# Self-attention: the order of the engines' work on a chunk, and where the residual and the row statistics are formed

**Profile.** The page is one execution under the profiler, slowest core; times in us unless marked ns, Lnnn a source line. Parts: engine busy times, 40 slices in busy tenths (PEclk is TensorE's granted clock), DMA queues, the critical chain, the costliest instruction groups (busy, mean ns, idle before and its releaser), DMA issues. The chain is left out here.

```text
span 1653.1 us, 55403 instructions
## 1 busy us (share of the span) xinstructions
PE 1449.0 (88%) x24409; PEld 1001.8 (61%) x24409; DVE 1063.6 (64%) x1699; ACT 904.2 (55%) x1206; POOL 835.6 (51%) x555
## 2 busy tenths in 40 slices
PE   4789999999999999999999999999986786748508
PEld 2357777777677777777777776777763454424207
DVE  7756666666666666666666666666546455585984
ACT  1445666556666556565665555666654554324752
POOL 5567666555666665556666555666502665210000
PEclk9899999999999999999999999999997897668859
DMA  5553344445334444443454454334304220010001
GB/s 167 129 146 103 102 117 126 114 114 140 104 102 110 119 124 118 131 112 103 104 125 122 111 144 109 102 103 121 86 21 131 53 52 14 1 39 0 1 0 52
DMA packets 90494, 155.96 MB, mean 94 GB/s; under 512 B 16704, under 2 KB 55496, under 8 KB 90256
## 3 DMA queue, kind: packets, MB, share of 16 engines
q1 hardware_dynamic: 88256, 150.92, 35.0%
q10 hardware_dynamic: 2000, 1.51, 0.3%
HBM read 60.95 MB, written 2.20 MB: 38 GB/s over the span
## 5 line engine op out<-in xcount | busy, mean ns | idle before, releaser
L638 DVE TENSOR_REDUCE MXP<-W_PS 128x1 f32<-128x512 f32 x768 | 499.1, 687 | 283.7 <-PE W_PS L450 283.7
L534 ACT ACTIVATE PR<-S_PS 128x1024 f32<-128x1024 f32 (+1 forms) x416 | 424.6, 1022 | 259.3 <-PE S_PS L398 251.3
L344 POOL TENSOR_TENSOR K_HI<-K,MCOL 128x512 f16<-128x512 f32 (+1 forms) x224 | 219.1, 978 | 426.0 <-ACT K L542 424.8
L346 POOL TENSOR_TENSOR K_LO<-K,K_HI 128x512 f16<-128x512 f32 (+1 forms) x224 | 291.8, 1303 | 17.6
L450 PE MATMUL W_PS<-STK,QS 105*128 105x512 f16 (+1 forms) x1024 | 269.8, 335 | 9.0 <-POOL STK L371 4.8
L398 PE MATMUL S_PS<-QS,STK 105*128 105x128 f16 (+1 forms) x3328 | 256.1, 220 | 1.0 <-DVE QS L652 1.0
L413 PEld LDWEIGHTS O_PS<-PR,V 128*17 128x17 f32 x13312 | 191.2, 98 | 79.3 <-issue 59.5
L413 PE MATMUL O_PS<-PR,V 128*17 128x64 f32 x13312 | 231.7, 220 | 7.5 <-ACT PR L534 7.2
L433 PE MATMUL W_PS<-WV_HI,CTX_HI 128*128 128x256 f16 (+1 forms) x832 | 228.3, 274 | 1.6 <-DVE WV_LO L611 1.4
L398 PEld LDWEIGHTS S_PS<-QS,STK 105*128 105x128 f16 (+1 forms) x3328 | 201.3, 99 | 44.4 <-DVE QS L652 1.1
L433 PE MATMUL W_PS<-WV_HI,CTX_LO 128*128 128x256 f16 (+1 forms) x832 | 227.8, 274 | 0.0
(11 more groups left out here) (248 smaller groups left out, 1639.8 us busy)
## 6 DMA issues: line engine op xcount, KB each, us to landing
CTX<-in_ctx_t SPq DMA_DIRECT2D x64, 800.5 KB, 6.0
STK<-K_HI SPq DMA_DIRECT2D x256, 128.0 KB, 2.5
STK<-K_HI SPq DMA_DIRECT2D x256, 72.1 KB, 2.1
STK<-K_LO SPq DMA_DIRECT2D x128, 128.0 KB, 2.7
STK<-K_LO SPq DMA_DIRECT2D x128, 72.1 KB, 2.1
QSTK<-STK SPq DMA_DIRECT2D x12, 192.0 KB
SQS<-QK_HI SPq DMA_DIRECT2D x32, 64.0 KB, 2.2
X<-in_x SPq DMA_DIRECT2D x1, 1536.0 KB, 15.7
```

What stands on the lines that cost most here:

```text
L344: pool.tensor_tensor(K_HI[:, m, lo:hi], k32, zero, ALU.add).then_inc(k_hi, 1)
L346: pool.tensor_tensor(K_LO[:, m, lo:hi], k32, K_HI[:, m, lo:hi], ALU.subtract).then_inc(k_lo, 1)
L534: nc.scalar.activation(PR[0:m, par, :], S_PS[par][0:m, :], ACT.Exp).then_inc(p_sb, 1)
L638: dve.tensor_reduce(MXP[:, j, at:at + 1], bank[:, :], AX.X, ALU.max).then_inc(mx_done, 1)
```

**Old kernel.**

| | before |
|---|---|
| median of 3 runs | 1654.8 us (1654.67 to 1655.96) |
| profiled execution, its own time | 1654.98 us |
| span in the profile | 1653.1 us |
| TensorE busy over the span | 88% |
| VectorE / ScalarE / GpSimd busy over the span | 64% / 55% / 51% |
| first and last row maximum of the chunks start at | 1285.8 and 1420.6 us |
| TensorE, matmuls of one chunk: scores L1021, products with V L1047, transposes L1072 | 7.9, 12.7, 20.9 us for 16 chunks |
| TensorE, projection L1059 | 24.7 us for 16 chunks |
| VectorE on one chunk: sum L1354, maximum L1358, row sum L1363, reciprocal L1365, statistics L1369 | 1210, 1220, 1209, 253, 427 ns |
| GpSimd on one chunk: subtraction L1224, normalisation L1229 | 1901, 1902 ns |
| ScalarE on one chunk: exponential L1167, copies L1159, L1164, L1171 | 1055, 1020, 383, 379 ns |

**Task.**

```python
def _L0_attn_ref(x, W_w, W_b, proj_w, proj_b, ln_g, ln_b, rpb):
    ...
    qkv = x @ W_w.T + W_b
    q, k, v = jnp.split(qkv, 3, axis=-1)
    q, k, v = (z.reshape(b, s, H, hd).transpose(0, 2, 1, 3) for z in (q, k, v))
    attn = jnp.einsum('bhqd,bhkd->bhqk', q, k) / jnp.sqrt(jnp.float32(d))
    causal = jnp.triu(jnp.ones((s, s), dtype=bool), k=1)
    attn = jnp.where(causal[None, None], -jnp.inf, attn)
    rel_idx = jnp.arange(s)[None, :] - jnp.arange(s)[:, None] + (s - 1)
    bias = rpb[rel_idx].transpose(2, 0, 1)
    attn = attn + bias[None]
    w = jax.nn.softmax(attn, axis=-1)
    o = jnp.einsum('bhqk,bhkd->bhqd', w, v)
    o = o.transpose(0, 2, 1, 3).reshape(b, s, d)
    out = o @ proj_w.T + proj_b
    y = x + out
    mu = jnp.mean(y, axis=-1, keepdims=True)
    var = jnp.var(y, axis=-1, keepdims=True)
    return (y - mu) / jnp.sqrt(var + LN_EPS) * ln_g + ln_b
...
x = x + _L0_attn_ref(_layernorm(x, axis=-1), ...)
x = x + _L0_ffn_ref(_layernorm(x, axis=-1), ...)
```

**Patch.** The units of a step move directly behind the scores on TensorE, ahead of the projection, and the projection moves ahead of the products with V. On ScalarE the units come between the two copies of a chunk, on VectorE the low halves (`TN`, `WT`) come one step later, between maximum and row sum. Residual and projection bias no longer enter through TensorE: GpSimd adds the bias to the residual for four chunks at a time (`RESIDUAL`), and VectorE adds the projection's result from PSUM, where ScalarE copied it. The six chains of the layer norms become four; rows 8 to 12 are normalised by ScalarE and GpSimd, as rows 0 to 7, where VectorE did it row by row. The units get other steps, two `XT` units move from step 17 to the end, and at the head some set-up work changes its place. Left out of the diff are allocations, semaphore names and the bodies of helpers that only read their statistics from other columns; `scale_rows(g)` now aggregates and scales the groups of rows that `CHAINED[g]` names.

```diff
 ]
 BESIDE = {
-    0: [("TN", 2, 0), ("TN", 2, 1)], 1: [("QK", 2, 0), ("VV", 1, 0)], 2: [("QK", 2, 1), ("VV", 1, 1)], 3: [("QK", 2, 2)],
-    4: [("QK", 2, 3), ("TN", 3, 0), ("TN", 3, 1)], 5: [("QK", 3, 0)], 6: [("QK", 3, 1), ("VV", 2, 0)], 7: [("QK", 3, 2), ("VV", 2, 1)],
-    8: [("QK", 3, 3)], 9: [("WT", 0, 0), ("WT", 0, 1)], 10: [("VV", 3, 0), ("WT", 0, 2)], 11: [("VV", 3, 1), ("WT", 0, 3)],
-    16: [("XT", 0, 0), ("XT", 0, 1)], 17: [("XT", 1, 0), ("XT", 1, 1)],
+    0: [("TN", 2, 0), ("TN", 2, 1)], 1: [("QK", 2, 0)], 2: [("QK", 2, 1)], 3: [("QK", 2, 2), ("TN", 3, 0)],
+    4: [("QK", 2, 3), ("TN", 3, 1)], 5: [("VV", 1, 0), ("QK", 3, 0)], 6: [("QK", 3, 1), ("VV", 1, 1)], 7: [("QK", 3, 2), ("VV", 2, 0)],
+    8: [("QK", 3, 3)], 9: [("VV", 2, 1), ("WT", 0, 0)], 10: [("WT", 0, 1), ("WT", 0, 2)], 11: [("VV", 3, 0)], 12: [("WT", 0, 3)],
+    13: [("VV", 3, 1)], 17: [("XT", 0, 0), ("XT", 0, 1)],
 }
-ENDING = [("XT", 2, 0), ("XT", 2, 1), ("XT", 3, 0), ("XT", 3, 1)]
+ENDING = [("XT", 1, 0), ("XT", 1, 1), ("XT", 2, 0), ("XT", 2, 1), ("XT", 3, 0), ("XT", 3, 1)]
 STEPS = TILES + 3
 WIDE = 4
 NARROW = 2
-WARM = 12
-NORMS = [(0, 8), (8, 13), (13, 16)]
+WARM = (12, 6)
+RESIDUAL = {2: 0, 4: 1, 6: 2, 9: 3}
+GROUPS = [(0, 8), (8, 13), (13, 16)]
+WEIGHTED = {13: (0, 4), 14: (4, 8), 17: (8, 13)}
 CHAIN = 12
-AGGREGATED = [8, 16, 21, 26, 29, 32]
 ROOT_GUESS = 1597463007.0
 MAXIMA = [(0, 4), (4, 8), (8, 13), (13, 16)]
+
+
+def column_of(t, again):
+
+    lo, hi = next(g for g in GROUPS if g[0] <= t < g[1])
+    return lo + t + (hi - lo) * again
+
+
+SPANS = [(0, 8), (8, 21), (21, 29), (29, 32)]
+CHAINED = [[(0, 0)], [(0, 1), (1, 0)], [(1, 1), (2, 0)], [(2, 1)]]
 
 
...
-        for _ in range(WARM):
-            pe.matmul(T_PS[:, 0:400], warm[:, 0:P], warm[:, 0:400], start=True, stop=True, skip_group_check=True)
-        for x in SETUP:
+
+        def busy(n):
+
+            for _ in range(n):
+                pe.matmul(T_PS[:, 0:400], warm[:, 0:P], warm[:, 0:400], start=True, stop=True, skip_group_check=True)
+
+        def project(t):
+
+            for g in range(KT):
+                last = pe.matmul(Y_PS[:, 0:D], OT[:, t % 2, g, :], WP[:, g, :], start=(g == 0), stop=(g == KT - 1))
+            return last
+
+        busy(WARM[0])
+        for at, x in enumerate(SETUP):
             setup(x)
-        pe.wait_ge(sm["in_wp"], 16)
-        pe.wait_ge(sm["bp_row"], 2)
-        for g in range(KT):
-            last = pe.matmul(Y_PS[:, 0:D], OT[:, 0, g, :], WP[:, g, :], start=(g == 0), stop=(g == KT - 1))
-        last.then_inc(sm["bp_ps"], 1)
+            if at == 1:
+                busy(WARM[1])
         scores(0)
         for s in range(STEPS):
             if live(s + 1):
                 scores(s + 1)
+            for x in BESIDE.get(s, []):
+                setup(x)
+            if s == 1:
+                pe.wait_ge(sm["in_wp"], 16)
+                pe.wait_ge(sm["bp_row"], 1)
+                project(0).then_inc(sm["bp_ps"], 1)
+            if live(s - 3):
+                t = s - 3
+                if t == 0:
+                    pe.wait_ge(sm["bp_row"], 2)
+                pe.wait_ge(sm["ot"], t + 1)
+                need(pe, sm["y_sb"], t)
+                project(t).then_inc(sm["y_ps"], 1)
             if live(s - 2):
                 t = s - 2
                 pe.wait_ge(sm["pt"], t + 1)
...
                 last.then_inc(sm["pv"], 1)
-            if live(s - 3):
-                t = s - 3
-                if t == 0:
-                    pe.wait_ge(sm["bp_row"], 3)
-                pe.wait_ge(sm["ot"], t + 1)
-                need(pe, sm["y_sb"], t)
-                pe.matmul(Y_PS[:, 0:D], CST[:, C_ID:C_ID + P], XN[:, t, :], start=True, stop=False)
-                pe.matmul(Y_PS[:, 0:D], ONE[0:1, :], BP[0:1, :], start=False, stop=False)
-                for g in range(KT):
-                    last = pe.matmul(Y_PS[:, 0:D], OT[:, t % 2, g, :], WP[:, g, :], start=False, stop=(g == KT - 1))
-                last.then_inc(sm["y_ps"], 1)
-            for x in BESIDE.get(s, []):
-                setup(x)
             if live(s - 1):
                 t = s - 1
                 if t == 0:
...
                     nc.scalar.activation(WHI[:, :, :], WRAW[:, :, :], ACT.Copy, scale=W_SCALE).then_inc(sm["w_hi"], 1)
+                if r == 1 and i == 1:
+                    act.wait_ge(sm["qk_hi"], 4)
+                    stack(act, 0, SKS, 0, QK_HI, 2)
+                    stack(act, 0, SKS, 2, QK_HI, 2)
             elif kind == "QK":
                 if r == 0 and i == 0:
                     act.wait_ge(sm["in_small"], 16 * N_SMALL)
...
                     .then_inc(sm["qk_32"], 1)
-                if r == 0 and i == 3:
-                    act.wait_ge(sm["qk_hi"], 4)
-                    stack(act, 0, SKS, 0, QK_HI, 2)
-                    stack(act, 0, SKS, 2, QK_HI, 2)
             elif kind == "VV":
                 values(x)
             elif kind == "WT":
...
         nc.scalar.activation(ZERO, CST[:, C_HM:C_HM + 1].broadcast_to([P, PAIRS * 2 * SQ]), ACT.Copy, scale=0.0).then_inc(sm["zero"], 1)
@@ -1157,6 +1180,10 @@
                 act.wait_ge(sm["p_ps"], t + 1)
                 need(act, sm["pv"], t - 1)
                 nc.scalar.activation(PT[:, t % 2, :, :], T_PS[:, :].rearrange("p (j r) -> p j r", j=PAIRS), ACT.Copy).then_inc(sm["pt"], 1)
+            for x in BESIDE.get(s, []):
+                setup(x)
+            if live(s - 2):
+                t = s - 2
                 act.wait_ge(sm["pv"], t + 1)
                 need(act, sm["y_ps"], t - 1)
                 if t == 0:
@@ -1165,30 +1192,27 @@
             if live(s):
                 act.wait_ge(sm["t_sub"], s + 1)
                 nc.scalar.activation(T[:, s % 3], T[:, s % 3], ACT.Exp, scale=1 / 16).then_inc(sm["t_exp"], 1)
-            if live(s - 3):
-                t = s - 3
-                act.wait_ge(sm["y_ps"], t + 1)
-                nc.scalar.activation(XN[:, t, :], Y_PS[:, 0:D], ACT.Copy).then_inc(sm["y_sb"], 1)
             if s == 12:
                 act.wait_ge(sm["chain"], CHAIN)
                 centred(range(0, 4))
             if s == 13:
                 centred(range(4, 8))
-            if s == 15:
-                act.wait_ge(sm["chain"], CHAIN * 2)
+            if s == 16:
+                act.wait_ge(sm["chain"], 2 * CHAIN)
+                centred(range(8, 13))
                 normal_again(range(0, 4))
-            if s == 16:
+            if s == 17:
                 normal_again(range(4, 8))
-            for x in BESIDE.get(s, []):
-                setup(x)
-        act.wait_ge(sm["chain"], CHAIN * 4)
-        normal_again(range(8, 13))
         setup(ENDING[0])
         setup(ENDING[1])
-        act.wait_ge(sm["chain"], CHAIN * 6)
-        normal_again(range(13, 16))
+        act.wait_ge(sm["chain"], 3 * CHAIN)
+        normal_again(range(8, 13))
         setup(ENDING[2])
         setup(ENDING[3])
+        act.wait_ge(sm["chain"], 4 * CHAIN)
+        normal_again(range(13, 16))
+        setup(ENDING[4])
+        setup(ENDING[5])
 
     @block.gpsimd
     def _(pool):
...
             setup(x)
-        pool.wait_ge(sm["wg_clip"], 2)
-        pool.tensor_tensor(blk, blk, wide[1], ALU.mult).then_inc(sm["wg_val"], 1)
         for s in range(STEPS):
             if live(s):
                 pool.wait_ge(sm["t_max"], s + 1)
@@ -1228,18 +1250,27 @@
                 pool.wait_ge(sm["t_sum"], 2 * t + 2)
                 pool.tensor_tensor(T[:, t % 3], T[:, t % 3], SM[:, t % 2].unsqueeze(3).broadcast_to([P, PAIRS, 2, SQ]),
                                    ALU.mult).then_inc(sm["t_norm"], 1)
-            if 8 <= s < 12:
-                t = 4 * (s - 8)
+            for x in BESIDE.get(s, []):
+                setup(x)
+            if s == 1:
+                pool.wait_ge(sm["wg_clip"], 2)
+                pool.tensor_tensor(blk, blk, wide[1], ALU.mult).then_inc(sm["wg_val"], 1)
+            if s in RESIDUAL:
+                r = RESIDUAL[s]
+                pool.wait_ge(sm["bp_row"], 2)
+                pool.wait_ge(sm["tr_ps"], 2 * r + 2)
+                pool.tensor_tensor(XN[:, 4 * r:4 * r + 4, :], XN[:, 4 * r:4 * r + 4, :], BP[:, :].unsqueeze(1).broadcast_to([P, 4, D]), ALU.add)\
+                    .then_inc(sm["xp"], 1)
+            if 10 <= s < 14:
+                t = 4 * (s - 10)
                 pool.wait_ge(sm["xn"], TILES)
                 pool.tensor_tensor(X[:, t:t + 4, :], X[:, t:t + 4, :], LB[:, :].unsqueeze(1).broadcast_to([P, 4, D]), ALU.add)\
                     .then_inc(sm["xb"], 1)
-            if s in (13, 14):
-                lo = 4 * (s - 13)
-                pool.wait_ge(sm["xz"], lo + 4)
-                pool.tensor_tensor(XN[:, lo:lo + 4, :], XN[:, lo:lo + 4, :], LG[:, :].unsqueeze(1).broadcast_to([P, 4, D]), ALU.mult)\
+            if s in WEIGHTED:
+                lo, hi = WEIGHTED[s]
+                pool.wait_ge(sm["xz"], hi)
```

(99 more changed lines are left out.)

1 line of the change is left out of this document (removed).

**Effect.** The edit saved 2.5% of the run time.

| | before | after |
|---|---|---|
| median | 1655.2 us (1654.7 to 1656.0, 4 runs) | 1613.9 us (1612.9 to 1616.2, 4 runs) |
| ratio | | 0.9752, 95% interval 0.9735 to 0.9769 |
| profiled execution, its own time | 1654.98 us | 1616.18 us |
| span in the profile | 1653.1 us | 1614.4 us |
| TensorE / VectorE / ScalarE / GpSimd busy | 88 / 64 / 55 / 51% | 88 / 66 / 56 / 53% |

The changed kernel is 41.3 us faster. The next table follows that through the stage. It gives, in us of the span, when VectorE starts the row maximum of a chunk (the chunks count from 0) and its first operation on the input of the next stage.

What follows compares the result with a forecast made beforehand. TensorE's loop was taken to bound the steps at 6.7 instead of 9.0 us, with VectorE close. Steps 20, head 6 and end 3 less 1 us sum to 28 us, so 1626.8 us, range 1609 to 1643 us.

Steps and rivals of the forecast that it cites:

- The loop of TensorE: Self-attention steps: scores, projection, products, transposes 4.2 us plus some 2.5 us of units, 6.7 instead of 9.0 us a step.
- 20 us "of the possible 35" for the steps: Self-attention steps: 20 us gained of a possible 35, since VectorE with 4.8 us a step comes close.
- The end, 3 us for fewer chains less 1 for two more transposing units: End of the stage: two chains fewer and rows 8 to 12 in one piece give 3 us; six transposing units cost 1.
- The matmuls, 27.2 us "all on its loop": Projection: residual and bias matmuls, 14.0 and 13.2 us of TensorE, go; 1.7 us a step, all on its loop.
- The wait before the products with V: TensorE's steps: products come behind units and projection, so most of the 11.0 us wait before them falls away.
- ScalarE "loses its copy, 6.1 us": Projection: VectorE adds from PSUM, an estimated 0.45 us a chunk, and ScalarE loses its copy, 6.1 us.
- VectorE as the next limit: Self-attention steps: VectorE, with 4.8 us a step, comes close to TensorE's 6.7 us.
- off the path: GpSimd's added work: four operations of about 2.4 us, claimed to be off the path.
- The head: Stage start: chunk 0's subtraction waits behind a 2.78 us weight product, chunk 1's sum behind low halves; 6 us gain.
- The way to a slower kernel: VectorE's PSUM reading, 7 us, holds the projection's bank and delays sums; about 1662 us; chance of slower 0.04.

**Why the prediction came out right in direction and range, and too small in size.**

The prediction was 1626.8 us with 1609 to 1643 us as its range; 1613.9 us was measured, 41.3 us faster instead of 28. The main cause of the outcome: TensorE's loop became shorter in the steps (two matmul groups less for each chunk of 128 rows, products behind the projection so that it no longer waits for their input), the chains of the norm (short VectorE operations on the row statistics, each waiting for the one before) left the last steps, and VectorE takes the projection from PSUM itself, without which the new order gains nothing. Measured one by one: taking the matmuls out of the kernel before, with VectorE reading PSUM, gave 17.4 us; undoing the order of units, projection and products alone in the changed kernel cost 17.2 us, undoing the chains and the way of rows 8 to 12, with two transposing units, 13.0 us; and putting ScalarE's copy of the projection back alone cost 41.5 us, the whole gain. The parts overlap, so they don't add up to 41.3. The other steps for the units and the new set-up at the head were not undone alone.

- **The loop of TensorE, forecast at 6.7 us a step instead of 9.0: the length came out, partly by luck.** Between the row maxima of chunks 2 and 11 a step takes 6.4 us (6.6 from chunk 1). But the forecast filled 6.7 us with TensorE's work alone, and TensorE was busy for 5.2 us a step (51.6 us in ten steps); the rest is waiting, most of it for GpSimd. The 9.0 us it was set against was an average over all steps: before, a step took 8.3 us between chunks 2 and 11, and the last four, with the chains, 11.9 us each.
- **20 us "of the possible 35" for the steps, because VectorE comes close: mis-sized.** From the first to the last maximum 33.2 us were won, 18.4 of them up to chunk 11 and 14.8 in the last four steps. So 20 us was about right for the steps up to chunk 11 only.
- **The end, 3 us for fewer chains less 1 for two more transposing units: the other term that was mis-sized.** The prediction put these into a term of their own. The chains stood inside the last steps, ahead of a chunk's sum: with six chains put back, one addition with its wait, the statistics and a chain stood for 9.6 us directly ahead of the sum of chunk 15, and the kernel took 13.0 us more. Behind the last maximum only 1.1 us was won, chains and units together.
- **The matmuls, 27.2 us "all on its loop": too much.** Out of the kernel before, with VectorE reading PSUM, they gave 17.4 us; back in the changed kernel with VectorE copying they cost 14.6 us (1628.5 us). Other waits took their place: with them out of the kernel before, TensorE waited 18.6 us for GpSimd's normalisation, where it had waited 6.5.
- **The wait before the products with V, 11.0 us, was to fall away: right.** It is 0.4 us now, and with the order undone it came back, 5.9 us in the 75 us looked at.
- **ScalarE "loses its copy, 6.1 us": the step that was missing.** The prediction noted busy time of an engine that was half idle and gave it nothing in the sum. What counted here is where the copy stands: behind the copy of the products and the exponential. In the new order the products come after the projection, so the copy waits for them too, and VectorE's statistics and its next sum wait for the copy. With it back the step takes 9.4 us and the kernel 1655.4 us. TensorE's clock has a part in that: between the maxima of chunks 1 and 11 its granted clock was 0.80 instead of 0.90, and TensorE was busy 12 us longer in these ten steps; no run separates the two. In the kernel before, moving only the copy to VectorE gave nothing: 1655.1 us against 1655.0. That fits its order, in which the projection ended last and ScalarE waited for it (15.4 us), so that the copy could start at once. The Trainium skill, page "Perfetto Trace Analysis", section "Optimizing Scalar/DVE Operations", says that some operations can be done by either of the two engines and that work may be moved to ScalarE when VectorE is saturated. Here both had room (36.3 and 32.6 of 50 us busy), and the load did not decide. That the place in ScalarE's list did is read from the timeline; the copy at another place of that list was not run.
- **VectorE as the next limit, 4.8 us a step: the figure was right, the engine wrong.** In the changed kernel GpSimd is the full one, 45.4 of 50 us against VectorE's 36.3, and TensorE's wait of 22.6 us before the transposes (6.5 before) is for it. The four bias additions of 2.37 us, which the prediction called off the path, go to this engine; what they cost alone was not measured.
- **The head, 6 us: right in size.** The first maximum starts 5.1 us earlier. The sum of chunk 1 no longer waits behind the low halves (VectorE operations of the units) and starts at 1281.9 instead of 1293.1 us, but at chunk 2's maximum the lead is down to 6.8 us.
- **The way to a slower kernel**, VectorE's reading holding up TensorE, was not taken: the addition holds the projection's bank for 0.42 us, and VectorE waits for the projection rather than the other way round.

**What to carry to other kernels.**

When the order of one engine's list changes, follow what every other engine's next instruction then waits for: here a 0.4 us copy on a half idle engine was worth the whole change in one order, and nothing in another. Average the step over the stretch that the change touches, and treat the steps that carry extra work apart; a chain of short dependent operations in the list ahead of the work that feeds the other engines holds them all up. When two kernels wait differently, compare TensorE's granted clock and its busy time for the same matmuls before the whole difference is put down to the waits. After a gain, look for the engine that is full now, since the next change has to start there.

**What the runs showed of the hardware.**

Three of VectorE's scalings in SBUF took about twice as long while GpSimd was at work. The scalings of the bias and of the gate weights, in the kernel before, with GpSimd idle from 1273.8 to 1280.58 us (timeline):

```profile
1276.27 0.67 DVE L1291 TENSOR_SCALAR BIAS<-BIAS 128x1024 f32<-128x1024 f32 x1
1276.86 0.94 DVE L1293 TENSOR_SCALAR WN<-WN 128x1536 f32<-128x1536 f32 x1
1277.84 0.96 DVE L1295 TENSOR_SCALAR WN<-WN 128x1536 f32<-128x1536 f32 x1
```

and in the changed kernel, where GpSimd's four low halves of the queries and keys run beside them:

```profile
1272.97 7.60 POOL L1226 TENSOR_TENSOR QK_LO<-QK,QK_HI 128x512 f16<-128x512 f32 x4 [3.31 <-ACT QK L1126]
...
1274.27 1.64 DVE L1321 TENSOR_SCALAR BIAS<-BIAS 128x1024 f32<-128x1024 f32 x1
1275.83 1.90 DVE L1323 TENSOR_SCALAR WN<-WN 128x1536 f32<-128x1536 f32 x1
1277.77 1.79 DVE L1325 TENSOR_SCALAR WN<-WN 128x1536 f32<-128x1536 f32 x1
```

The bias scaling went from 0.67 to 1.64 us, the two others from 0.94 and 0.96 to 1.90 and 1.79 us, and GpSimd's low halves took 1.90 us each where alone they took 1.15. Together VectorE lost 2.8 us here (5.33 against 2.57), directly ahead of the first chunk's sum, so a part of the head's gain may have gone back. The Trainium skill, page "SBUF — State Buffer", section "Who interferes with whom", says that VectorE's `tensor_scalar` can run in a mode that takes the port pair it shares with GpSimd, and that the one who comes second waits for the whole instruction. The trace agrees: both engines slowed down, by the durations above. The row reductions, 1.22 us each, did not change.

TensorE's granted clock was lower with ScalarE's copy back, and its matmuls longer. In that kernel TensorE waited 2.76 us ahead of one step's scores, and the four projection matmuls behind them took 1.67 us; in a step of the changed kernel where it waited 0.44 us for its next scores, they took 1.03 us, at a granted clock of 1.00 from 1340 to 1350 us. From 1300 to 1350 us the granted clock was 0.84 in the one and 0.97 in the other, between the levels of 1.2 GHz (0.50) and 2.4 GHz (1.00).
